# Attention, output projection and linear layer behind each chunk: turns and projections on TensorE in halves of two blocks

## The chip, the cores and the metric

One core of one Trainium2 chip runs the whole program. The metric is device time in microseconds of one execution; before the change three timed runs gave 453.71, 454.14 and 456.36 us, median 454.14.

## What is computed

The input is 2048 rows of 128 numbers. Attention has 16 heads over a shared latent of width 64, is causal, and a full softmax stands over the keys. Its output goes through `Wout`, is added to the input and normalised; a linear layer on fp8-rounded values follows, then a second residual and a second normalisation.

```
Q = (x @ Wq.T);  q_lat = Q @ q_to_latent;  latent_k, latent_v = x @ Wk_down.T, x @ Wv_down.T
attn = softmax(causal(q_lat @ latent_k.T / 8));  heads = (attn @ latent_v) @ v_up
x = layernorm(x + heads @ Wout.T)
x = layernorm(x + fp16(fp8(x)) @ fp16(fp8(weight)).T + bias)
```

## The kernel before

The 2048 rows are four chunks of 512 (`NC`, `CW`), each four blocks of 128 (`BC`, `BT`). A unit is one chunk of queries and one head, 64 in all; a unit of chunk c has 4(c + 1) key tiles. All key tiles in a row are 640 slots, and every engine's program is a loop over the same slots. In a slot TensorE issues one score tile (L880, keys by queries, into a bank `t_bank`), usually one max tile some slots ahead (L861, queries by keys, into one of four score banks `s_all`), and the four value matmuls of the tile six slots before (L887). ScalarE takes each score tile through the exponential (L727, `exp_tile`). VectorE (DVE) reduces the max tiles (L1134 and L1147) and so empties the score banks. POOL splits the maxima into three bf16 parts; TensorE turns these (L939, `turn_max`) and ScalarE copies them into the query rows (L740).

Four banks `t_bank` serve everything else. One of them holds the running values, so three go round: `borrow` gives each user the bank that has been free longest, in the order of the slots, and `claim` on TensorE waits until the user before has been read out. A score tile therefore waits for what was claimed three claims earlier.

Behind the first three chunks stands further work, put into the slots of the chunk after it by tables counted from `AFTER`: a turn of the heads (L948, `turn_heads`, f32), its copy on ScalarE (L746), the output projection (L959, `attend`, f32), its copy into `z` (L752), the residual and its statistics on POOL and DVE, a turn of the rounded result (L968, `turn_y`, bf16), its copy (L756), the linear layer (L979, `linear`) and its copy (L760). Each of the four is 16 matmuls of 32 columns in one slot, a whole bank of 512 columns and one copy of 512 columns: 12 such places in all. TURN_HEADS_AT is slots 81, 209 and 401, AFTER is 85, 213 and 405. The fourth chunk has code of its own behind the last slot (`..._half`), which already works in halves.

The sequence on TensorE in a slot, and on ScalarE:

```
PE:  score_tile, turn_max, (project_values), turn_heads, attend, turn_y, linear, max_tile, values
ACT: exp_tile, copy_max, (copy_values), copy_sums, copy_heads, copy_attention, copy_y, round_ffn
```

Of the kernel before, what the change touches and what calls it, by code (L numbers as in the profile page):

```python
# [5 lines left out]
def postln_block_kernel(nc, x, xT, wqT, wk_down, wv_down, q2lT, v_upT, woutT, ffn_wT, ffn_bias, out):  # L6
# [14 lines left out]
    BT = 128  # L21
# [104 lines left out]
    TURN_Y_AT = {g + 46: c for c, g in enumerate(AFTER)}  # L126
    LINEAR_AT = {g + 50: c for c, g in enumerate(AFTER)}
# [59 lines left out]
    with ExitStack() as ctx:  # L187
# [287 lines left out]
        def _(pool):  # L475
# [100 lines left out]
            def scale_heads(n):  # L576
# [3 lines left out]
                if c >= 2:  # L580
                    pool.wait_ge(heads_turned, c - 1)
# [32 lines left out]
            def add_f(c):  # L614
                pool.wait_ge(y_biased, c + 1)
                pool.wait_ge(ffn_rounded, c + 1)
# [49 lines left out]
        def _(act):  # L666
# [75 lines left out]
            def copy_heads(c):  # L742
                act.wait_ge(heads_turned, c + 1)
                if c >= 2:
                    act.wait_ge(attn_ready, c - 1)
                act.activation(heads_t[:, c % 2, :], used_bank(BANK_H[c])[:], ACT.Copy).then_inc(heads_copied, 1)  # L746
# [7 lines left out]
            def copy_y(c):  # L754
                act.wait_ge(y_turned, c + 1)
                act.activation(y_t[:, c % 2, :], used_bank(BANK_Y[c])[:], ACT.Copy).then_inc(y_copied, 1)  # L756

            def round_ffn(c):
                act.wait_ge(ffn_ready, c + 1)
                act.activation(flat(ring(f_h, c)), used_bank(BANK_F[c])[:], ACT.Copy).then_inc(ffn_rounded, 1)  # L760

            def copy_heads_half(a):
                act.wait_ge(heads_turned, HALVES + a + 1)
# [8 lines left out]
            def copy_y_half(a):  # L772
                act.wait_ge(y_turned, HALVES + a + 1)
# [3 lines left out]
            def round_ffn_half(a):  # L777
                act.wait_ge(ffn_ready, HALVES + a + 1)
# [31 lines left out]
        def _(pe):  # L810
# [132 lines left out]
            def turn_heads(c):  # L943
                bank = claim(BANK_H[c])
                pe.wait_ge(heads_scaled, 6 * (c + 1))
                for b in range(BC):
                    for m in range(0, BT, COL):
                        mm = pe.matmul(bank[m:m + COL, b * BT:(b + 1) * BT], heads_q[:, c % 2, b, m:m + COL], ident_f[:],  # L948
                                       start=True, stop=True)
                mm.then_inc(heads_turned, 1)  # L950

            def attend(c):
                bank = claim(BANK_ATTEND[c])
                pe.wait_ge(heads_copied, c + 1)
                pe.wait_ge(tail_loaded, 48)
                for b in range(BC):
                    for m in range(0, BT, COL):
                        i = queries(b, m)
                        mm = pe.matmul(bank[m:m + COL, b * BT:(b + 1) * BT], heads_t[:, c % 2, i:i + COL], wout_sb[:],  # L959
# [3 lines left out]
            def turn_y(c):  # L963
                bank = claim(BANK_Y[c])
                pe.wait_ge(y_rounded, c + 1)
                for b in range(BC):
                    for m in range(0, BT, COL):
                        mm = pe.matmul(bank[m:m + COL, b * BT:(b + 1) * BT], y8[:, place(c, b), m:m + COL], ident_b[:],  # L968
# [3 lines left out]
            def linear(c):  # L972
                bank = claim(BANK_F[c])
# [351 lines left out]
```

## Time and profile before

| | us |
|---|---|
| median of three runs | 454.14 |
| lowest and highest | 453.71, 456.36 |
| the profiled execution | 456.69 |
| its span, first to last instruction | 454.9 |
| around the span | 1.79 |

The span is that of the one profiled execution, and all rows below are of it. "PE" is TensorE's matmuls and "PEld" its weight loads, "DVE" is VectorE, "ACT" ScalarE. Line numbers (L880) are those of the kernel before. A row of the timeline gives the start, the time from the first start to the last end of the instructions merged in it, the engine, the line, what is written and read, the shapes, the count, and in brackets the idle time of the engine ahead of it with the one that ended it.

### The profile page before, as it was taken

What the parts mean: (1) busy time and instruction counts of PE and PEld (TensorE: products, weight loads), DVE (VectorE), ACT (ScalarE), POOL (GpSimd) and SP (SyncE); (2) the same over time, 40 slices, a digit from 0 to 9 for tenths busy, and PEclk for the clock granted to TensorE, in tenths of its full rate; (3) what the DMA queues carried; (4) which work ended last, traced back from release to release, by engine and by line L of the source; (5) the groups of instructions that cost most, each with busy time, mean ns of one, the idle gap of its engine ahead of it and who ended that gap; (6) DMA issues with size and microseconds to landing.
All of it is one profiled execution on the core that took longest, in us unless ns stands there. A gap on an engine that the chain in (4) does not pass through costs nothing.

```text
span 454.9 us, 24960 instructions
## 1 busy us (share of the span) xinstructions
PE 424.6 (93%) x10620; PEld 279.8 (62%) x10620; DVE 382.5 (84%) x865; ACT 384.1 (84%) x794; POOL 188.5 (41%) x533
## 2 busy tenths in 40 slices
PE   8899999898989999999999999899999999999971
PEld 4566656566656566666666675676666667766540
DVE  4698898898999989989899999799899999987017
ACT  3679988898989779898989897799989999999952
POOL 6666647659863321833531312216426112122111
PEclk9999999999999999999999999999999999999975
DMA  4554432212231300200202001000201000000000
GB/s 135 126 150 129 100 86 58 57 39 68 55 84 56 65 3 4 56 3 18 76 4 66 4 3 55 3 5 3 56 4 42 12 4 4 4 4 3 3 4 24
DMA packets 13167, 19.06 MB, mean 42 GB/s; under 512 B 2044, under 2 KB 9588, under 8 KB 13056
## 3 DMA queue, kind: packets, MB, share of 16 engines
q1 hardware_dynamic: 12408, 16.60, 13.8%
q8 instruction: 84, 1.38, 1.3%
q0 software_dynamic: 416, 0.70, 0.7%
q14 instruction: 27, 0.22, 0.2%
q10 hardware_dynamic: 232, 0.16, 0.1%
HBM read 11.63 MB, written 4.19 MB: 35 GB/s over the span
## 4 chain that ended last, share of the span: by engine, by line
PE 60%; DVE 14%; ACT 12%; issue 6%; POOL 4%; DMA 2%; SPq 1%; ACTq 0%; DVEq 0%; POOLq 0%
PE t_bank L880 19%; PE s_all L861 18%; PE t_bank L887 18%; ACT probs L727 8%; DVE tile_max L1134 8%; ACT q_aug L740 2%; DVE masked_scores L1147 2%; PE t_bank L939 1%; PE t_bank L827 1%; DMA q2l_sb<-in_q2lT 1%; DMA k_parts_dram<-k_parts 1%; PE s_all L865 1%; POOL probs L547 1%; DMA k_aug<-k_parts_dram 1%; PE t_bank L959 1%
## 5 line engine op out<-in xcount | busy, mean ns | idle before, releaser
L727 ACT ACTIVATE probs<-t_bank 128x512 f32<-128x512 f32 (+3 forms) x640 | 314.7, 537 | 41.1 <-PE t_bank L880 27.6
L880 PE MATMUL t_bank<-q_aug,k_aug 99*32 99x512 bf16 (+3 forms) x2560 | 244.7, 349 | 4.6 <-ACT z L752 1.5
L1134 DVE TENSOR_REDUCE tile_max<-s_all 128x2 f32<-128x1024 f32 x192 | 229.0, 1216 | 21.5 <-PE s_all L861 18.8
L861 PE MATMUL s_all<-k_aug,q_aug 72*32 72x512 bf16 (+3 forms) x2560 | 238.9, 349 | 6.8 <-DVE tile_max L1134 4.6
L887 PE MATMUL t_bank<-probs,v_head 128*32 128x128 f32 x4352 | 235.0, 272 | 3.8 <-POOL probs L547 3.1
L887 PEld LDWEIGHTS t_bank<-probs,v_head 128*32 128x32 f32 x4352 | 143.1, 110 | 65.2 <-issue 5.7
L861 PEld LDWEIGHTS s_all<-k_aug,q_aug 72*32 72x32 bf16 x2560 | 75.4, 96 | 45.0 <-DVE tile_max L1134 32.5
L880 PEld LDWEIGHTS t_bank<-q_aug,k_aug 99*32 99x32 bf16 x2560 | 75.7, 94 | 28.4 <-ACT q_aug L740 8.8
L1147 DVE CUSTOM_DVE_ANT_0 masked_scores<-s_all,mask 128x128 bf16<-128x128 f32 x192 | 85.0, 482 | 9.1 <-PE s_all L861 2.1
L547 POOL TENSOR_SCALAR_AFFINE_SELECT probs<-probs 128x512 f32<-128x512 f32 x64 | 40.8, 638 | 39.7 <-ACT probs L727 25.0
L535 POOL CAST max_parts<-neg_max 128x4 bf16<-128x4 f32 x63 | 12.3, 195 | 102.3 <-DVE neg_max L1153 102.0
L740 ACT ACTIVATE q_aug<-t_bank 3x512 bf16<-3x512 f32 x64 | 37.6, 587 | 3.3 <-PE t_bank L939 1.5
L574 POOL TENSOR_TENSOR sums<-sums,more_sums 128x128 f32<-128x128 f32 x24 | 11.0, 457 | 57.7 <-ACT sums L736 57.7
L1143 DVE TENSOR_REDUCE tile_max<-s_all 128x1 f32<-128x128 f32 (+1 forms) x64 | 28.6, 484 | 5.3 <-PE s_all L865 4.6
L939 PE MATMUL t_bank<-ident_b,max_parts 128*3 128x128 bf16 x256 | 24.9, 218 | 0.7 <-DVE max_parts L1165 0.5
L1172 DVE STREAM_TRANSPOSE turned<-sums 128x128 f32<-128x128 f32 x24 | 7.4, 309 | 20.6 <-POOL sums L574 20.5
L939 PEld LDWEIGHTS t_bank<-ident_b,max_parts 128*3 128x3 bf16 x256 | 17.2, 84 | 9.1 <-issue 1.3
L865 PE MATMUL s_all<-mask,ident_b 128*32 128x128 bf16 x256 | 16.2, 220 | 0.0
L527 POOL COPY v_head<-v_all 128x32 f32<-128x32 f32 (+3 forms) x64 | 16.1, 252 | 0.0
L1147 DVE DVE_READ_ACCUMULATOR2_ANT tile_max<- 128x1 f32 x192 | 15.9, 83 | 0.1
L541 POOL TENSOR_TENSOR max_parts<-max_rest,max_parts 128x4 bf16<-128x4 f32 x63 | 13.0, 207 | 5.0
L537 POOL TENSOR_TENSOR max_rest<-neg_max,max_parts 128x4 f32<-128x4 f32 x63 | 12.6, 201 | 5.3
(128 smaller groups left out, 237.1 us busy)
## 6 DMA issues: line engine op xcount, KB each, us to landing
q_aug<-q_parts_dram SPq DMA_DIRECT2D x14, 288.0 KB
k_aug<-k_parts_dram SPq DMA_DIRECT2D x42, 96.0 KB
k_aug<-k_aug SPq DMA_DIRECT2D x12, 108.0 KB
q_parts_dram<-q_parts SPq DMA_DIRECT2D x10, 128.0 KB, 2.6
k_parts_dram<-k_parts SPq DMA_DIRECT2D x10, 128.0 KB, 3.1
xT_sb<-in_xT SPq DMA_DIRECT2D x4, 256.0 KB, 3.4
x_sb<-in_x SPq DMA_DIRECT2D x16, 64.0 KB, 2.9
out<-z SPq DMA_DIRECT2D x3, 256.0 KB, 2.3
```

The costliest lines, as they stand in the source:

```text
L527: pool.tensor_copy(v_head[:, s, 0:n, b * D:(b + 1) * D], v_all[:, 0:n, h * D:(h + 1) * D]).then_inc(v_ready, 1)
L547: pool.affine_select(out=d, in_=d, compare_op=ALU.is_ge, fill=0.0, base=0, pattern=[[0, BC], [1, BT]], channel_multiplier=-1).then_inc(mas ...
L727: act.activation(probs[:, p + o:p + CW], used_bank(BANK_T[g])[:, o:CW], ACT.Exp).then_inc(t_exped, 1)
L740: act.activation(q_aug[MAX_ROW:MAXED, u % Q_RING, :], used_bank(BANK_M[u])[TURN_ROW:TURN_ROW + PARTS, :], ACT.Copy).then_inc(max_copied, 1)
L861: mm = pe.matmul(s_bank[i % S_RING][m:m + COL, 0:w], q_aug[0:ROWS, u % Q_RING, r * BT + m:r * BT + m + COL], keys, start=True, stop=c > 0)
L865: mm = pe.matmul(s_bank[i % S_RING][m:m + COL, w - BT:w], ident_b[:, m:m + COL], mask[:, CW - BT:], start=False, stop=True)
L880: mm = pe.matmul(bank[m:m + COL, o:CW], k_aug[0:MAXED, j // BC, h, j % BC * BT + m:j % BC * BT + m + COL], q_aug[0:MAXED, u % Q_RING, o:CW ...
L887: return pe.matmul(to, v_head[:, v_slot(UNITS[u][1]), g - F[u], :], probs[:, p:p + BT], start=start, stop=stop)
L939: mm = pe.matmul(bank[TURN_ROW:TURN_ROW + PARTS, r * BT:(r + 1) * BT], max_parts[:, u % M_RING, r, 0:PARTS], ident_b[:], start=True, stop= ...
L1134: dve.tensor_reduce(tile_max[:, u % M_RING, r:r + 2, cc], scores, AX.X, ALU.max).then_inc(s_reduced, 1)
L1143: dve.tensor_reduce(tile_max[:, u % M_RING, r, c:c + 1], s_bank[i % S_RING][:, 0:w], AX.X, ALU.max).then_inc(s_reduced, 1)
L1147: dve.tensor_tensor_reduce(masked_scores[:, r % 2, 0:w], s_bank[i % S_RING][:, 0:w], mask[:, CW - w:], 1.0, -3.0e38, ALU.add, ALU.max, til ...
```

## The change

Each of the 12 places becomes two halves of two blocks, 8 matmuls and a bank of its own each, of which 256 columns are used, and a copy of 256 columns each. The two halves stand two slots apart, those of the turn of the heads three. The first half of that turn stands one slot earlier than the whole stood, the second two later; the projection's halves stand one and three slots later; those of the turn of `y` and of the linear layer one slot earlier and one later. The projection waits for both copied halves of the heads, each half of the linear layer for its own half of `y`. The residual's addition on POOL moves two slots later in its table. Semaphores count halves.

```diff
-    TURN_HEADS_AT = {SUMS_AT[6 * c + 5] + 12: c for c in range(NC - 1)}
+    TURN_HEADS_AT = {SUMS_AT[6 * c + 5] + 11 + 3 * a: 2 * c + a for c in range(NC - 1) for a in range(2)}
-    ATTEND_AT = {g: c for c, g in enumerate(AFTER)}
-    ADD_X_AT = {g + 4: c for c, g in enumerate(AFTER)}
+    ATTEND_AT = {g + 1 + 2 * a: 2 * c + a for c, g in enumerate(AFTER) for a in range(2)}
+    ADD_X_AT = {g + 6: c for c, g in enumerate(AFTER)}
-    TURN_Y_AT = {g + 46: c for c, g in enumerate(AFTER)}
-    LINEAR_AT = {g + 50: c for c, g in enumerate(AFTER)}
+    TURN_Y_AT = {g + 45 + 2 * a: 2 * c + a for c, g in enumerate(AFTER) for a in range(2)}
+    LINEAR_AT = {g + 49 + 2 * a: 2 * c + a for c, g in enumerate(AFTER) for a in range(2)}
...
+        def half_of(tensor, n):
+            first = n // 2 % 2 * BC + n % 2 * 2
+            return tensor[:, first:first + 2]
...
             def add_x(c):
-                pool.wait_ge(attn_copied, c + 1)
+                pool.wait_ge(attn_copied, 2 * (c + 1))
...
+            def columns(n):
+                return slice(n % 2 * 2 * BT, (n % 2 + 1) * 2 * BT)
-            def copy_attention(c):
-                act.wait_ge(attn_ready, c + 1)
+            def copy_attention(n):
+                c = n // 2
+                act.wait_ge(attn_ready, n + 1)
                 if c >= 2:
                     act.wait_ge(stored[c - 2], 16)
-                act.activation(flat(ring(z, c)), used_bank(BANK_ATTEND[c])[:], ACT.Copy).then_inc(attn_copied, 1)
+                act.activation(flat(half_of(z, n)), used_bank(BANK_ATTEND[n])[:, 0:2 * BT], ACT.Copy).then_inc(attn_copied, 1)
...
-            def turn_heads(c):
-                bank = claim(BANK_H[c])
-                pe.wait_ge(heads_scaled, 6 * (c + 1))
-                for b in range(BC):
+            def turn_heads(n):
+                bank = claim(BANK_H[n])
+                pe.wait_ge(heads_scaled, 6 * (n // 2 + 1))
+                for b in range(2):
                     for m in range(0, BT, COL):
-                        mm = pe.matmul(bank[m:m + COL, b * BT:(b + 1) * BT], heads_q[:, c % 2, b, m:m + COL], ident_f[:],
-                                       start=True, stop=True)
+                        mm = pe.matmul(bank[m:m + COL, b * BT:(b + 1) * BT], heads_q[:, n // 2 % 2, n % 2 * 2 + b, m:m + COL],
+                                       ident_f[:], start=True, stop=True)
                 mm.then_inc(heads_turned, 1)
-            def attend(c):
-                bank = claim(BANK_ATTEND[c])
-                pe.wait_ge(heads_copied, c + 1)
+            def attend(n):
+                bank = claim(BANK_ATTEND[n])
+                pe.wait_ge(heads_copied, 2 * (n // 2 + 1))
...
-            def linear(c):
-                bank = claim(BANK_F[c])
-                pe.wait_ge(y_copied, c + 1)
+            def linear(n):
+                bank = claim(BANK_F[n])
+                pe.wait_ge(y_copied, n + 1)
```

`copy_heads`, `copy_y`, `round_ffn` and `turn_y` change in the same way, and the code behind the last slot waits for `2 * HALVES` in place of `HALVES` on the semaphores that now count halves.

TensorE behind the third chunk, before, from the score tile of slot 400 (the number behind `t_bank` is the bank; `heads_q` into `t_bank` is the turn of the heads, `s_all` a max tile, `probs,v_head` values):

```order
L880 MATMUL t_bank3<-q_aug,k_aug 32x512 x4
L861 MATMUL s_all<-k_aug,q_aug 32x512 x4
L887 MATMUL t_bank1<-probs,v_head 32x128 x4
L880 MATMUL t_bank2<-q_aug,k_aug 32x512 x4
L948 MATMUL t_bank0<-ident_f,heads_q 32x128 x16
L861 MATMUL s_all<-k_aug,q_aug 32x512 x4
```

The same place now:

```order
L891 MATMUL t_bank1<-q_aug,k_aug 32x512 x4
L959 MATMUL t_bank3<-ident_f,heads_q 32x128 x8
L872 MATMUL s_all<-k_aug,q_aug 32x512 x4
L898 MATMUL t_bank2<-probs,v_head 32x128 x4
L891 MATMUL t_bank0<-q_aug,k_aug 32x512 x4
L872 MATMUL s_all<-k_aug,q_aug 32x512 x4
```

The first half of the turn now stands ahead of the max tile of slot 400, the whole stood behind the score tile of slot 401.

TensorE a few slots on, before, from the score tile of slot 405 (`wout_sb,heads_t` is the projection, `max_parts` a turned maximum):

```order
L880 MATMUL t_bank3<-q_aug,k_aug 32x512 x4
L959 MATMUL t_bank2<-wout_sb,heads_t 32x128 x16
L861 MATMUL s_all<-k_aug,q_aug 32x512 x4
L887 MATMUL t_bank1<-probs,v_head 32x128 x2
L939 MATMUL t_bank0<-ident_b,max_parts 3x128 x4
L880 MATMUL t_bank3<-q_aug,k_aug 32x512 x4
L861 MATMUL s_all<-k_aug,q_aug 32x512 x4
L887 MATMUL t_bank1<-probs,v_head 32x128 x4
L880 MATMUL t_bank2<-q_aug,k_aug 32x512 x4
```

And now, from the same slot:

```order
L891 MATMUL t_bank3<-q_aug,k_aug 32x512 x4
L872 MATMUL s_all<-k_aug,q_aug 32x512 x4
L898 MATMUL t_bank2<-probs,v_head 32x128 x2
L950 MATMUL t_bank0<-ident_b,max_parts 3x128 x4
L891 MATMUL t_bank1<-q_aug,k_aug 32x512 x4
L970 MATMUL t_bank3<-wout_sb,heads_t 32x128 x8
L872 MATMUL s_all<-k_aug,q_aug 32x512 x4
L898 MATMUL t_bank2<-probs,v_head 32x128 x4
L891 MATMUL t_bank0<-q_aug,k_aug 32x512 x4
```

The projection stood ahead of the turned maximum and its bank was the one of the second score tile behind; now the maximum comes first, and that tile takes the maximum's bank.

ScalarE in the same slots, before (`q_aug` is the copied maximum, `z` the projection's copy):

```order
L740 ACTIVATE q_aug<-t_bank0 3x512
L752 ACTIVATE z<-t_bank2 128x512
L727 ACTIVATE probs<-t_bank3 128x512
L727 ACTIVATE probs<-t_bank2 128x512
L727 ACTIVATE probs<-t_bank0 128x512
```

And now:

```order
L746 ACTIVATE q_aug<-t_bank0 3x512
L733 ACTIVATE probs<-t_bank1 128x512
L763 ACTIVATE z<-t_bank3 128x256
L733 ACTIVATE probs<-t_bank0 128x512
L733 ACTIVATE probs<-t_bank1 128x512
L763 ACTIVATE z<-t_bank3 128x256
```

An exponential now stands between the maximum's copy and the first half of z, and two between the halves.

## Rows read from the trace of the kernel before

**Rows 1.** Head of the page: busy time, share of the span, instructions.
```profile
PE 424.6 (93%) x10620; PEld 279.8 (62%) x10620; DVE 382.5 (84%) x865; ACT 384.1 (84%) x794; POOL 188.5 (41%) x533
```
**Rows 2.** Windows: length, busy PE, PEld, DVE, ACT, POOL, granted clock, DMA, GB/s.
```profile
70.00:84.00 14.00, 12.62 (x352) 9.07 (x348) 11.51 (x34) 11.16 (x23) 9.41 (x25) 1.00 0.17 47
160.00:180.00 20.00, 19.70 (x516) 13.65 (x508) 17.31 (x36) 17.05 (x33) 4.58 (x14) 1.00 0.01 3
285.00:298.00 13.00, 11.94 (x324) 8.29 (x316) 10.01 (x22) 9.93 (x19) 2.90 (x7) 1.00 0.02 4
```
**Rows 3.** Timeline of TensorE behind the first chunk, slots 80 to 87.
```profile
74.92 0.24 PE L861 MATMUL s_all<-k_aug,q_aug 72*32 72x128 bf16 x4 [0.56 <-DVE tile_max L1134]
...
75.21 0.39 PE L880 MATMUL t_bank<-q_aug,k_aug 99*32 99x512 bf16 x4
75.43 1.04 PE L948 MATMUL t_bank<-ident_f,heads_q 128*32 128x128 f32 x32
76.30 0.28 PE L861 MATMUL s_all<-k_aug,q_aug 72*32 72x256 bf16 x4
...
78.50 1.05 PE L959 MATMUL t_bank<-wout_sb,heads_t 128*32 128x128 f32 x32
...
79.59 0.22 PE L939 MATMUL t_bank<-ident_b,max_parts 128*3 128x128 bf16 x1
...
81.36 0.24 PE L880 MATMUL t_bank<-q_aug,k_aug 99*32 99x128 bf16 x4 [0.82 <-ACT z L752]
```
**Rows 4.** Timeline of TensorE behind the second chunk, slots 208 and 213.
```profile
161.98 0.24 PE L861 MATMUL s_all<-k_aug,q_aug 72*32 72x128 bf16 x4 [0.20 <-DVE tile_max L1134]
...
165.62 0.33 PE L880 MATMUL t_bank<-q_aug,k_aug 99*32 99x384 bf16 x3
166.05 1.08 PE L959 MATMUL t_bank<-wout_sb,heads_t 128*32 128x128 f32 x32
```
**Rows 5.** Timeline of TensorE behind the third chunk, slots 400 and 407.
```profile
287.89 0.40 PE L861 MATMUL s_all<-k_aug,q_aug 72*32 72x512 bf16 x4 [0.35 <-DVE tile_max L1134]
...
294.70 0.40 PE L880 MATMUL t_bank<-q_aug,k_aug 99*32 99x512 bf16 x4 [0.71 <-ACT z L752]
```
**Rows 6.** Timeline of TensorE at three bf16 turns and linear layers.
```profile
112.28 0.41 PE L979 MATMUL t_bank<-w_q,y_t 128*32 128x128 bf16 x16 [0.21 <-ACT q_aug L740]
...
194.91 0.39 PE L880 MATMUL t_bank<-q_aug,k_aug 99*32 99x512 bf16 x4
195.41 0.41 PE L968 MATMUL t_bank<-ident_b,y 128*32 128x128 bf16 x16
...
324.72 0.40 PE L880 MATMUL t_bank<-q_aug,k_aug 99*32 99x512 bf16 x4
325.17 0.41 PE L979 MATMUL t_bank<-w_q,y_t 128*32 128x128 bf16 x16
```
**Rows 7.** Timeline of ScalarE behind the first chunk.
```profile
75.71 0.60 ACT L727 ACTIVATE probs<-t_bank 128x512 f32<-128x512 f32 x1 [0.65 <-PE t_bank L880]
...
80.09 0.59 ACT L740 ACTIVATE q_aug<-t_bank 3x512 bf16<-3x512 f32 x1 [0.82 <-PE t_bank L939]
80.70 0.60 ACT L752 ACTIVATE z<-t_bank 128x512 f32<-128x512 f32 x1
```
**Rows 8.** Copies of the heads, whole and half: ns min/median/max, first and last start.
```profile
L746 ACT ACTIVATE heads_t<-t_bank x3: 597/597/598, 76.6 to 289.7; 128x512 f32<-128x512 f32 x3
L765 ACT ACTIVATE heads_t<-s_all x2: 384/384/384, 440.3 to 441.2; 128x256 f32<-128x256 f32 x2
```
**Rows 9.** Timeline of VectorE behind the first projection.
```profile
79.81 1.23 DVE L1134 TENSOR_REDUCE tile_max<-s_all 128x2 f32<-128x1024 f32 x1 [1.00 <-PE s_all L861]
```

More of the change, by code:

```diff
@@ L740, in copy_max, with copy_heads, copy_y, round_ffn @@
                 act.activation(q_aug[MAX_ROW:MAXED, u % Q_RING, :], used_bank(BANK_M[u])[TURN_ROW:TURN_ROW + PARTS, :], ACT.Copy).then_inc(max_copied, 1)
[L742 to L749 removed]
+            def columns(n):
+                return slice(n % 2 * 2 * BT, (n % 2 + 1) * 2 * BT)
+            def copy_heads(n):
+                c = n // 2
+                act.wait_ge(heads_turned, n + 1)
+                if c >= 2:
+                    act.wait_ge(attn_ready, 2 * (c - 1))
+                act.activation(heads_t[:, c % 2, columns(n)], used_bank(BANK_H[n])[:, 0:2 * BT], ACT.Copy).then_inc(heads_copied, 1)
+            def copy_attention(n):
+                c = n // 2
+                act.wait_ge(attn_ready, n + 1)
                 if c >= 2:
                     act.wait_ge(stored[c - 2], 16)
[L752 to L760 removed]
+                act.activation(flat(half_of(z, n)), used_bank(BANK_ATTEND[n])[:, 0:2 * BT], ACT.Copy).then_inc(attn_copied, 1)
+            def copy_y(n):
+                act.wait_ge(y_turned, n + 1)
+                act.activation(y_t[:, n // 2 % 2, columns(n)], used_bank(BANK_Y[n])[:, 0:2 * BT], ACT.Copy).then_inc(y_copied, 1)
+            def round_ffn(n):
+                act.wait_ge(ffn_ready, n + 1)
+                act.activation(flat(half_of(f_h, n)), used_bank(BANK_F[n])[:, 0:2 * BT], ACT.Copy).then_inc(ffn_rounded, 1)
             def copy_heads_half(a):
[L763 removed]
+                act.wait_ge(heads_turned, 2 * HALVES + a + 1)
                 w = slice(2 * BT * a, 2 * BT * (a + 1))
@@ L950, in turn_heads @@
                 mm.then_inc(heads_turned, 1)
-            def attend(c):
-                bank = claim(BANK_ATTEND[c])
-                pe.wait_ge(heads_copied, c + 1)
+            def attend(n):
+                bank = claim(BANK_ATTEND[n])
+                pe.wait_ge(heads_copied, 2 * (n // 2 + 1))
                 pe.wait_ge(tail_loaded, 48)
-                for b in range(BC):
+                for b in range(2):
                     for m in range(0, BT, COL):
-                        i = queries(b, m)
-                        mm = pe.matmul(bank[m:m + COL, b * BT:(b + 1) * BT], heads_t[:, c % 2, i:i + COL], wout_sb[:],
+                        i = queries(n % 2 * 2 + b, m)
+                        mm = pe.matmul(bank[m:m + COL, b * BT:(b + 1) * BT], heads_t[:, n // 2 % 2, i:i + COL], wout_sb[:],
@@ L960, in attend, with turn_y @@
                                        start=True, stop=True)
                 mm.then_inc(attn_ready, 1)
[L963 to L966, printed above, removed]
+            def turn_y(n):
+                bank = claim(BANK_Y[n])
+                pe.wait_ge(y_rounded, n // 2 + 1)
+                for b in range(2):
                     for m in range(0, BT, COL):
-                        mm = pe.matmul(bank[m:m + COL, b * BT:(b + 1) * BT], y8[:, place(c, b), m:m + COL], ident_b[:],
+                        mm = pe.matmul(bank[m:m + COL, b * BT:(b + 1) * BT], half_of(y8, n)[:, b, m:m + COL], ident_b[:],
@@ L969, in turn_y @@
                                        start=True, stop=True)
                 mm.then_inc(y_turned, 1)
-            def linear(c):
-                bank = claim(BANK_F[c])
-                pe.wait_ge(y_copied, c + 1)
+            def linear(n):
+                bank = claim(BANK_F[n])
+                pe.wait_ge(y_copied, n + 1)
                 pe.wait_ge(weights_ready, WEIGHT_STEPS)
-                for b in range(BC):
+                for b in range(2):
                     for m in range(0, BT, COL):
-                        i = b * BT + m
-                        mm = pe.matmul(bank[m:m + COL, b * BT:(b + 1) * BT], y_t[:, c % 2, i:i + COL], w_q[:],
+                        i = (n % 2 * 2 + b) * BT + m
+                        mm = pe.matmul(bank[m:m + COL, b * BT:(b + 1) * BT], y_t[:, n // 2 % 2, i:i + COL], w_q[:],
```

16 lines of the change are left out of this document (8 added, 8 removed).

## The prediction

> **What bounds the kernel now.** I read the head of the page first: TensorE is busy 93% of the span, VectorE and ScalarE 84% each [rows 1]. That is an average, so I went to the table of windows over the places that the change touches. Around the first and the third set of turns and projections TensorE is idle 1.38 of 14 us and 1.06 of 13 us; around the second only 0.30 of 20 us [rows 2]. The granted clock is 1.00 in all three, the 2.4 GHz level, so the clock plays no part. ScalarE and VectorE have 2 to 3 us of idle time in each of these windows. So TensorE's queue sets the pace there, and what can be won is time in which that queue stood still at a wait.
>
> Then I read the timeline of TensorE through each place, for pauses. One reading aid: a 512-column group of four matmuls is recorded as 0.39 us, but the next group starts 0.22 us after it (75.21 to 75.43) [rows 3]. An idle time that the profile prints is therefore 0.39 - 0.22 = 0.17 us shorter than the issue time lost. With that the losses are:
> - In the slot where the change puts the first half of each turn, the max matmul waits for VectorE (DVE) to empty a score bank: 0.56 + 0.17 = 0.73 us in the first chunk [rows 3], 0.20 + 0.17 = 0.37 in the second [rows 4], 0.35 + 0.17 = 0.52 in the third [rows 5].
> - Behind the projection: 0.82 + 0.17 = 0.99 us in the first chunk [rows 3], 0.71 + 0.17 = 0.88 in the third [rows 5]. In the second the projection itself starts late: 165.62 + 0.165 (a 384-column group, three quarters of 0.22) is 165.79, and it starts at 166.05, 0.26 late [rows 4].
> - At the bf16 turn and the linear layer: 0.21 + 0.17 = 0.38 us in the first chunk; in the second 195.41 - 194.91 - 0.22 = 0.28; in the third 325.17 - 324.72 - 0.22 = 0.23 [rows 6].
>
> Why the 0.99 and the 0.88? The projection shares its slot with the last diagonal values and a turned maximum (slots 85 and 405). ScalarE sits idle 0.82 us for the maximum, which queues behind all 16 projection matmuls, copies it at 80.09, then copies z until 81.30; the second score tile behind the projection needs z's bank and starts at 81.36 [rows 3, 7].
>
> **The change part by part.** Arithmetic on TensorE stays: 16 matmuls become 8 and 8, each with its own claim of a bank. DVE and POOL keep their instructions in order. What changes is position and the copies.
>
> Turns of the heads, f32. Sixteen matmuls hold the queue 76.30 - 75.43 = 0.87 us [rows 3], so a half holds it 0.435. The first half now stands behind the score tile one slot earlier, ahead of the max matmul that waits for DVE anyway. It fits into 0.73 and 0.52 wholly, into 0.37 up to that. Gain 0.435 + 0.37 + 0.435 = 1.24 us. The second half stays on the path; it only moves. The heads themselves are there in time, since POOL scales the last of them four slots ahead.
>
> Projection. It leaves the slot of the turned maximum. In the first chunk that maximum starts at 79.59 and its copy ends at 80.09 + 0.59 = 80.68, 1.09 us after [rows 3, 7]. The tile that takes this bank is now two score tiles on; between lie a score tile (0.11 to 0.22), half a projection (0.435), a max and a value group (0.22 each): 0.98 to 1.1 us. So some 0.0 to 0.1 us is late in place of 0.99 or 0.88. In the second chunk the projection no longer takes the maximum's bank; the 0.26 goes. Gain 0.99 + 0.26 + 0.88 = 2.13 us; what is late next is in the allowance below.
>
> The bf16 turn and the linear layer. A tile's bank comes back 0.50 (75.21 to the exponential at 75.71) + 0.60 (the exponential) + 0.06 (z ends 81.30, the tile starts 81.36) = 1.16 us after its score tile starts [rows 3, 7]. Where a turned maximum lies between, the half that claims behind it (third chunk: slot 454) stands 0.22 x 4 = 0.88 to 1.1 us behind that start, one group more where the maximum holds its columns up: 0.06 to 0.28 us late, in place of 0.38, 0.28 and 0.23 = 0.89. I take 0.5 for the three together: gain 0.4 us.
>
> Twelve more claims. Three banks go round between tiles, so a score tile behind a bf16 half finds its bank two slots and the half old (a slot is three groups of 0.22, so 0.66): 1.31 + 0.11 = 1.42 us against 1.16 needed, 0.26 to spare; behind an f32 half 1.31 + 0.435 = 1.75. With no backlog on ScalarE that costs nothing. The trace has no claim in this place, so bounds: nothing, or 0.28 us each as just worked out (3.4 us for 12). A claim can even pay, where the tile behind would have waited elsewhere; the pauses above are counted already, so I bound that side by the second halves of the turns, 0.435 us in each of three chunks. I take 0.05 us each, near the lower end because nothing here has a backlog: cost 0.6 us.
>
> ScalarE. A 512-column copy takes 0.597 us, a 256-column one 0.384 [rows 8]: 2 x 0.384 - 0.597 = 0.171 us more for each of 12, 2.05 us in all. A window of rows 2 holds two such copies, 0.34 us, against ScalarE's idle 2.84, 2.95 and 3.07 us there: I cost it at nothing; without that cover it is 2.05 us. The Trainium skill ("Perfetto Trace Analysis", Optimizing Scalar/DVE Operations) says that grouping into larger operations helps throughput if the engine is saturated, while an unsaturated engine that causes bubbles elsewhere may finish sooner with its instructions broken up. By the first half of that rule the 2.05 us would be lost; by the second it is hidden, as the idle times just given have it.
>
> Behind that, the residual's addition on POOL waits for both halves of z; its place in the queue stays, and for z in the third chunk POOL waits already. The statistics on DVE stand six slots behind the first half. Cost nothing.
>
> Sum: 1.24 + 2.13 + 0.4 - 0.6 = 3.17, say 3.1 us. Against the profiled execution's own 456.69 us (span 454.9 and 1.79 around it) this makes 453.6. That execution is 2.55 us above the median of the timed runs, 454.14, with the same instructions; against the median the prediction is 451.0.
>
> **The rivals.**
> 1. The gain is given back to DVE: with the pauses gone the max matmuls meet banks that VectorE has not emptied. For it: the pauses in front of the first halves are such waits. Against it: DVE itself is idle 1.00 us behind the first projection, for want of tiles, and 2.5 to 3 us in each window of rows 2 [rows 2, 9]. If it holds, the projection's 2.13 is lost again and 0.8 to 1.0 of the rest stays: about 453.3.
> 2. Slower: ScalarE becomes the pace. It decides from the point where its backlog passes the 0.26 us of spare bank time; one extra copy of 0.384 in front of an exponential does that, if it falls beside a turned maximum. Then the 2.05 us of copies are on the path, nothing is won at the projection, and the turn's 1.24 goes against the allowance: about 454.14 + 2.05 = 456.2; with 0.28 at each of 12 claims as well, 459.6. Against it: ScalarE's idle time.
> 3. More is won: the second halves of turns and the projections' halves also fall into waits for DVE, since 0.435 fits where 0.87 did not. Three second turns give 1.3 us, and with no claim costing anything 0.6 more: 451.0 - 1.9 = 449.1. For it: DVE nearly keeps pace with TensorE in these stretches. Against it: few more waits of that size are seen there.
>
> **How the numbers follow.** My forecast 0.62, rival 1 0.18, rival 2 0.08, rival 3 0.12. The forecast's own spread is 450.0 to 452.5, by the bounds on the linear layer and by the timed runs, which lie up to half a per cent apart. The range takes in rival 1 and most of rival 3: 449.3 to 454.6. One per cent, 4.5 us, is about what a measurement of this kernel can tell from no change. Faster by more than that is below 449.6: most of rival 3, and a little of the forecast, 0.13. Slower by more is above 458.7: the far end of rival 2, 0.03. The rest, 0.84, is within 1%.
>
> **What would show it.** In the profile after, the first half of each f32 turn should start in the slot where TensorE waited for DVE, and that idle time should shrink to 0.1 to 0.3 us. No score tile should wait 0.7 to 0.8 us for z. TensorE's idle time in the first and third window should fall by about 1 us each, while its busy time stays. ScalarE's busy time should grow by about 2 us or less. The prediction is wrong if score tiles or halves wait 0.2 us or more for exponentials at most of the 24 claims, if the waits for DVE grow by as much as those for ScalarE shrink, or if the time falls below 449.3.

## The result, and the profile after

The changed kernel takes 453.73 us in the median of 20 runs (451.18 to 455.21); the kernel before, run beside it, 455.58 (453.4 to 458.24). The ratio is 0.9951 with an interval of 0.9933 to 0.9969: 2.2 us faster (1.4 to 3.1), inside one per cent. (The ratio is estimated from the single runs; it is not the quotient of the two medians.) The forecast was 3.1 us, a ratio of 0.9932: just beyond that interval. The forecast time, 451.0 us, counted from 454.14, the median of three earlier runs; beside the changed kernel the kernel before took 455.58. So 1.4 of the 2.7 us between 451.0 and 453.73 are that starting point, and the rest is gain that did not come.

The head of the page after answers to [rows 1]; TensorE's busy time is the same, the span is 2.9 us shorter:

```profile
PE 424.4 (94%) x10620; PEld 280.1 (62%) x10620; DVE 383.3 (85%) x865; ACT 384.7 (85%) x806; POOL 188.6 (42%) x533
```

The windows that answer to [rows 2] (length, busy PE, PEld, DVE, ACT, POOL, granted clock, DMA share, GB/s):

```profile
70.00:84.00 14.00, 13.88 (x376) 9.91 (x372) 12.43 (x39) 12.76 (x28) 10.79 (x27) 1.00 0.16 47
160.00:180.00 20.00, 19.86 (x520) 13.98 (x516) 17.48 (x43) 17.87 (x38) 4.85 (x14) 1.00 0.02 4
285.00:298.00 13.00, 12.90 (x348) 9.29 (x344) 11.04 (x17) 11.02 (x23) 4.32 (x13) 1.00 0.01 3
```

TensorE's idle time fell from 1.38 to 0.12 us in the first window and from 1.06 to 0.10 in the third. That looks like more than was asked for, and misleads: a wait shorter than the 0.17 us by which a record overlaps the next group is not idle time at all. So the changes have to be read from starts. In the table of TensorE's waits (what it waits for, total us, times, longest), before:

```profile
PE s_all L861 <- DVE tile_max L1134: 4.6, 13, 0.6
PE t_bank L880 <- ACT z L752: 1.5, 2, 0.8
```

and after:

```profile
PE s_all L872 <- DVE tile_max L1145: 3.5, 10, 0.5
PE t_bank L990 <- issue: 0.4, 1, 0.4
```

Three waits for VectorE and both waits for z are gone, as forecast; a pause inside a linear layer is new, which waits for nothing that the profile shows ("issue").

**A table by stretches.** Between slots 64 and 480 the starts of the exponentials repeat from one execution to the next within some 0.02 us, except where TensorE pauses for "issue". The start of the program and its end do not repeat so. I therefore took from the timeline of ScalarE the start of the exponentials of slots 64, 80, 96 and so on, and their differences, in us (columns: 64 to 480 in all; 80 to 96, 204 to 228 and 400 to 416 hold the turns of the heads and the projections of the three chunks; 120 to 144, 252 to 276 and 448 to 464 the bf16 turns and linear layers):

```
                 64-480  80-96 204-228 400-416 120-144 252-276 448-464
before           278.09  12.78  17.65   12.86   15.99   15.58   10.40
after            276.66  11.71  17.29   11.79   16.11   15.71   11.19
again            276.38  11.70  17.29   11.79   16.08   15.67   10.75
attention_halves 275.53  11.70  17.29   11.79   15.95   15.54   10.40
linear_halves    279.66  12.80  17.65   12.86   16.67   15.67   11.13
clear_claims     276.43  11.75  17.32   11.75   16.47   15.62   10.66
moved_whole      275.64  11.56  17.31   11.70   16.25   15.57   10.41
turn_moved       276.51  12.16  17.27   12.34   15.96   15.54   10.40
split_copies     279.23  12.86  17.65   12.92   16.89   15.58   10.45
attention_far    276.65  11.45  17.20   11.64   17.41   15.54   10.40
linear_moved     277.66  12.79  17.65   12.85   15.64   15.51   10.36
norm_later       278.04  12.78  17.65   12.85   15.95   15.55   10.40
all_moves        274.76  11.56  17.31   11.68   15.59   15.42   10.34
all_and_bias     274.83  11.56  17.31   11.68   15.71   15.42   10.32
```

In the row "after" the attention part gains 1.07 + 0.36 + 1.07 = 2.50 us and the linear part loses 0.12 + 0.13 + 0.79 = 1.04.

**Where the gain came short.** TensorE after, first chunk (start, us, engine, line, written and read, shapes, count):

```profile
73.31 0.40 PE L891 MATMUL t_bank<-q_aug,k_aug 99*32 99x512 bf16 x4
73.63 0.65 PE L959 MATMUL t_bank<-ident_f,heads_q 128*32 128x128 f32 x16
74.28 0.24 PE L872 MATMUL s_all<-k_aug,q_aug 72*32 72x128 bf16 x4
...
77.95 0.28 PE L891 MATMUL t_bank<-q_aug,k_aug 99*32 99x256 bf16 x3
78.33 0.64 PE L970 MATMUL t_bank<-wout_sb,heads_t 128*32 128x128 f32 x16
...
79.73 0.40 PE L891 MATMUL t_bank<-q_aug,k_aug 99*32 99x512 bf16 x4
79.95 0.62 PE L970 MATMUL t_bank<-wout_sb,heads_t 128*32 128x128 f32 x16
```

(An f32 half is 8 products and 16 records.) The first half of the turn stands where TensorE had waited for VectorE. The second half of the projection starts 0.22 us after its score tile (79.73 to 79.95), at once. The first does not: the score tile, 256 columns, ends its issue 0.11 us after 77.95, at 78.06, and the half starts at 78.33, 0.27 late, with no idle time printed. ScalarE there:

```profile
77.18 1.10 ACT L733 ACTIVATE probs<-t_bank 128x512 f32<-128x512 f32 x2 [0.20 <-PE t_bank L891]
78.30 0.59 ACT L746 ACTIVATE q_aug<-t_bank 3x512 bf16<-3x512 f32 x1
```

The two exponentials end at 77.18 + 1.10 = 78.28; 0.05 later the half starts. Its bank is that of the score tile ahead of the turned maximum, three claims back (score tile, turned maximum, score tile, half), and that tile's exponential is the second of the two. The same in the third chunk:

```profile
290.05 0.38 PE L891 MATMUL t_bank<-q_aug,k_aug 99*32 99x512 bf16 x3
290.54 0.64 PE L970 MATMUL t_bank<-wout_sb,heads_t 128*32 128x128 f32 x16
```

Here 290.05 + 0.22 = 290.27, and the half starts at 290.54. Six halves stand in this pattern: both first halves just shown; three of the linear part (109.84 to 110.11, 192.59 to 192.87, 321.47 to 321.74), each 0.27 or 0.28 us late; and the second half of the turn of the second chunk, which follows the turned maximum itself:

```profile
162.16 0.39 PE L950 MATMUL t_bank<-ident_b,max_parts 128*3 128x128 bf16 x4
162.44 0.64 PE L959 MATMUL t_bank<-ident_f,heads_q 128*32 128x128 f32 x16
```

The score tile ahead is through at 162.16, and the half starts 0.28 later. Here only the last 0.06 us are a wait for the exponential, which ends at 162.39: the maximum's four products start 0.055 us apart, so that the half was due at 162.38. The chunk loses the 0.28 us all the same, since before the change products of the next tiles started beside those of this maximum (from 164.30 on), and now they queue behind the half. The six places make 1.64 us together. And in the linear layer of the third chunk:

```profile
323.01 0.39 PE L891 MATMUL t_bank<-q_aug,k_aug 99*32 99x512 bf16 x4
323.25 0.29 PE L990 MATMUL t_bank<-w_q,y_t 128*32 128x128 bf16 x5
323.95 0.24 PE L990 MATMUL t_bank<-w_q,y_t 128*32 128x128 bf16 x3 [0.42 <-issue]
```

The half stops in its middle: five products, and 0.70 us after the first of them the other three.

### The profile page after: what moved, and what is told of

It reads as the page before. It is cut to its first block, busy times and chain, and to the rows that moved or that the text cites. A ratio compares the mean times of both kernels' runs of the same rounds, so it can differ in the third digit from the quotient of the medians.

```text
span 452.0 us, 24986 instructions
## 1 busy us (share of the span) xinstructions
PE 424.4 (94%) x10620; PEld 280.1 (62%) x10620; DVE 383.3 (85%) x865; ACT 384.7 (85%) x806; POOL 188.6 (42%) x533
## 3 DMA queue, kind: packets, MB, share of 16 engines
q8 instruction: 84, 1.38, 1.3%
## 4 chain that ended last, share of the span: by engine, by line
PE 63%; DVE 13%; ACT 11%; issue 5%; POOL 3%; DMA 2%; SPq 1%; ACTq 0%; DVEq 0%; POOLq 0%
PE t_bank L891 20%; PE t_bank L898 19%; PE s_all L872 19%; ACT probs L733 9%; DVE tile_max L1145 7%; ACT q_aug L746 2%; DVE masked_scores L1158 2%; PE t_bank L950 1%; DMA k_parts_dram<-k_parts 1%; PE t_bank L838 1%; DMA q2l_sb<-in_q2lT 1%; PE s_all L876 1%; PE t_bank L970 1%; PE t_bank L959 1%; DMA k_aug<-k_parts_dram 1%
```

## The experiments

All times below are medians; a ratio is to runs of the kernel before on the same chip, and "the stretches" are the table above.

**The change once more, its two parts, and its claims moved.** `again` is the changed kernel. `attention_halves` has only the turns of the heads and the projections in halves, `linear_halves` only the bf16 turns and the linear layers. `clear_claims` has all, with the six waiting halves a slot away from that pattern:

```diff
-    TURN_HEADS_AT = {SUMS_AT[6 * c + 5] + 11 + 3 * a: 2 * c + a for c in range(NC - 1) for a in range(2)}
+    TURN_HEADS_AT = {SUMS_AT[6 * c + 5] + 11 + 2 * a: 2 * c + a for c in range(NC - 1) for a in range(2)}
-    ATTEND_AT = {g + 1 + 2 * a: 2 * c + a for c, g in enumerate(AFTER) for a in range(2)}
+    ATTEND_AT = {g + (1 if c == 1 else 2) + 2 * a: 2 * c + a for c, g in enumerate(AFTER) for a in range(2)}
-    TURN_Y_AT = {g + 45 + 2 * a: 2 * c + a for c, g in enumerate(AFTER) for a in range(2)}
-    LINEAR_AT = {g + 49 + 2 * a: 2 * c + a for c, g in enumerate(AFTER) for a in range(2)}
+    TURN_Y_AT = {g + (46 if c == 1 else 45) + 2 * a: 2 * c + a for c, g in enumerate(AFTER) for a in range(2)}
+    LINEAR_AT = {g + 50 + 2 * a: 2 * c + a for c, g in enumerate(AFTER) for a in range(2)}
```

> The changed kernel unaltered. Theory A (claims): six halves claim the bank of the score tile that stands just ahead of a turned maximum, and each waits about 0.27 us for that tile's exponential; the rest of the kernel gains by position. Theory C (chance): the pause of 0.70 us in the middle of the last half of the linear layer, which the profile after shows, belongs to that one execution. By A the six waits stand here again at 0.25 to 0.30 us each. By C the pause is gone or elsewhere; if it belongs to the program, 0.6 to 0.8 us stand at the same half again. The ratio to the kernel before is 0.994 to 0.997 either way.

Measured: 453.93 us, ratio 0.9948 (0.9915 to 0.9982). Every stretch of the attention part is the same within 0.01 us, and the six places are there again: theory A holds. The last stretch is 10.75 in place of 11.19: the pause in the linear layer came at the same product, but took 0.14 us in place of 0.58. So 0.44 us of the loss in "after" was that one execution's; another pause of the kind came elsewhere (0.21 us, between the stretches listed). The linear part costs 0.09 + 0.09 + 0.35 = 0.53 us here, 0.39 without the 0.14.

> Halves for the turn of the heads and the projection alone; the bf16 turn and the linear layer stay whole, where they stood. Theory A: the attention part gave 1.07 + 0.36 + 1.07 = 2.5 us and the other part cost 0.3, so this is 2.5 us faster than before, ratio 0.9945. Theory B (copies): what the forecast missed are the extra copies on ScalarE, 0.171 us each; six of them, 1.0 us, are gone here, so this is about 3.2 us faster than before, ratio 0.993.

Measured: 453.72 us, 0.9943 (0.9922 to 0.9964); 64 to 480 falls by 2.56 us, as theory A had it and not B (3.2). The attention part makes the whole gain.

> Halves for the bf16 turn and the linear layer alone; the turn of the heads and the projection stay whole, where they stood. Theory A: three waits of 0.27 us and some smaller ones come in place of 0.38, 0.28 and 0.23, so 0 to 0.4 us slower than before, ratio 1.0000 to 1.0009. Theory B: six extra copies, 1.0 us slower, ratio 1.0023.

Measured: 457.25 us, 1.0015 (0.9989 to 1.0041); 64 to 480 grows by 1.57 us. Two pauses for "issue" are most of it: in the stretch 120 to 144 TensorE starts at 114.60 what was due at 114.02, in 448 to 464 at 328.41 what was due at 327.82, 0.58 and 0.59 us. Without them the three linear stretches lose 0.10 + 0.09 + 0.14 = 0.33 us. Halving the linear part wins nothing.

> The change with the halves moved by a slot where one claimed the bank of the score tile just ahead of a turned maximum: the projection one slot later behind the first and third chunk, the second half of the turn of the heads one slot earlier, the bf16 turn one slot later behind the second chunk, the linear layer one slot later everywhere. Same claims, same copies. Theory A: the six waits of 0.27 us go, 1.6 us faster than the change, 3.5 to 3.9 us faster than before, ratio 0.9915 to 0.9925. Theory B: the copies are the same, so the time is that of the change, ratio 0.995.

Measured: 454.29 us, 0.9947 (0.9926 to 0.9969); 64 to 480 is 276.43, not 1.6 us under the change. The waits had only moved. TensorE and ScalarE of this run, first chunk:

```profile
77.29 0.23 PE L891 MATMUL t_bank<-q_aug,k_aug 99*32 99x128 bf16 x3
77.73 0.65 PE L970 MATMUL t_bank<-wout_sb,heads_t 128*32 128x128 f32 x16 [0.21 <-ACT q_aug L746]
```
```profile
75.31 1.76 ACT L733 ACTIVATE probs<-t_bank 128x512 f32<-128x512 f32 x3
77.09 0.59 ACT L746 ACTIVATE q_aug<-t_bank 3x512 bf16<-3x512 f32 x1
77.70 0.55 ACT L733 ACTIVATE probs<-t_bank 128x256 f32<-128x256 f32 x2
```

One slot later the half claims the maximum's own bank and waits for its copy, which ends at 77.68; it starts at 77.73 and was due at 77.35, 0.38 us late. ScalarE works without a gap from 75.31 to 78.25. My theory that the pattern alone was the fault fell: in both places, one tile and two behind a turned maximum, a further claim waits for ScalarE's row of exponentials and that copy of 0.59 us.

**Is it halving or the place?** `moved_whole` is the kernel before with whole turns, projections and copies, and other slots; `turn_moved` has the first of these lines alone:

```diff
-    TURN_HEADS_AT = {SUMS_AT[6 * c + 5] + 12: c for c in range(NC - 1)}
-    ATTEND_AT = {g: c for c, g in enumerate(AFTER)}
-    ADD_X_AT = {g + 4: c for c, g in enumerate(AFTER)}
+    TURN_HEADS_AT = {SUMS_AT[6 * c + 5] + 11: c for c in range(NC - 1)}
+    ATTEND_AT = {g + (1 if c == 1 else 2): c for c, g in enumerate(AFTER)}
+    ADD_X_AT = {g + 6: c for c, g in enumerate(AFTER)}
```

> The kernel before with whole turns, projections and copies, only moved: the turn of the heads one slot earlier (ahead of the max tile that waits for VectorE), the projection behind the turned maximum (two slots later, one in the second chunk). All changes are of the trace, between slots 64 and 480, against the kernel before. Theory A (the gain comes from the place, not from halving): the whole turn of 0.87 us fits into the waits for VectorE by 0.73, 0.37 and 0.52 us, and the projection's 2.13 us go less 0.2 to 0.4 for each claim near the maximum: -2.0 to -3.1 us, as much as the halves of the attention part alone (-2.6). Rival H (halving is needed, since a whole projection and its 0.60 us copy beside a turned maximum hold up the second score tile behind them again): -1.0 to 0 us.

> The kernel before with one change: the whole turn of the heads (16 matmuls, one copy of 512 columns) one slot earlier, ahead of the max tile that waits for VectorE; the projection stays where it was. Against the kernel before, between slots 64 and 480. Theory A (the wait covers the turn whole): -0.73, -0.37 and -0.52 in the three chunks, -1.3 to -1.7 us together. Rival (the turn pushes the max tiles and so VectorE back, and they give it back before the next unit): 0 to -0.6 us.

Measured: `moved_whole` 453.48 us, 0.9931 (0.9908 to 0.9955); the three attention stretches fall by 1.22 + 0.34 + 1.16 = 2.72 us, no less than with halves (2.50). In 120 to 144 a pause for "issue" costs it 0.26 us, so that 64 to 480 shows 2.45. `turn_moved` 453.22 us, 0.9953 (0.9929 to 0.9976), its stretches by 0.62 + 0.38 + 0.52 = 1.52 us, against waits of 0.73, 0.37 and 0.52 on the evidence of [rows 3 to 5]. TensorE there, the whole turn in place of the wait:

```profile
72.24 0.40 PE L880 MATMUL t_bank<-q_aug,k_aug 99*32 99x512 bf16 x4
72.56 1.08 PE L948 MATMUL t_bank<-ident_f,heads_q 128*32 128x128 f32 x32
73.46 0.24 PE L861 MATMUL s_all<-k_aug,q_aug 72*32 72x128 bf16 x4
```

Theory A holds: the place wins it, and halving is not needed. The projection's move is then worth 2.72 - 1.52 = 1.20 us; behind the first and third chunk it too waits for the maximum's copy, as in `clear_claims`, and behind the second for an exponential that stands behind that copy.

**What ScalarE's copies cost.** `split_copies` is the kernel before with each of the 12 copies cut in two, TensorE unchanged; the semaphore counts behind the second piece alone:

```diff
-                act.activation(heads_t[:, c % 2, :], used_bank(BANK_H[c])[:], ACT.Copy).then_inc(heads_copied, 1)
+                act.activation(heads_t[:, c % 2, 0:2 * BT], used_bank(BANK_H[c])[:, 0:2 * BT], ACT.Copy)
+                act.activation(heads_t[:, c % 2, 2 * BT:CW], used_bank(BANK_H[c])[:, 2 * BT:CW], ACT.Copy).then_inc(heads_copied, 1)
```

> The kernel before with TensorE unchanged and each of the 12 copies on ScalarE cut into two of 256 columns, which by the rows before costs 0.171 us each, 2.05 in all. Theory S (ScalarE's own row of work sets the pace where a tile waits for a copy: behind the two projections and at the six bf16 places, where a copy of 0.6 us is added for 0.22 us on TensorE): 0.17 us each at those eight, +0.9 to +1.4 us between slots 64 and 480, nothing at the three f32 turns. Theory C (the copies are covered by ScalarE's idle time): 0 to +0.3 us. Rival B (all of it is on the path): +1.9 to +2.1 us.

Measured: 456.95 us, 1.0004 (0.9977 to 1.0032). 64 to 480 grows by 1.14 us, of which 0.90 in the stretch 120 to 144, where this row stands:

```profile
112.20 0.38 PE L884 MATMUL t_bank<-q_aug,k_aug 99*32 99x512 bf16 x2
113.08 0.39 PE L884 MATMUL t_bank<-q_aug,k_aug 99*32 99x512 bf16 x2 [0.50 <-issue]
```

The second pair was due 0.11 us after the first and came 0.88 after it: 0.77 us is a pause for "issue". What is left, 1.14 - 0.77 = 0.37 us, is a fifth of the 2.05 us of the copies: 0.08 and 0.06 us behind the two projections, 0.05 at the last linear layer, 0.13 in the stretch 120 to 144, the rest outside those listed. Theory S is too high, theory C near. ScalarE is not the pace on average; it is in the 2 or 3 us behind a turned maximum.

**Farther from the maximum.** `attention_far` puts the projection's halves five and seven slots behind AFTER; its linear part is whole, as before the change (the new lines alone):

```diff
+    TURN_HEADS_AT = {SUMS_AT[6 * c + 5] + 11 + (5 if c == 1 else 3) * a: 2 * c + a for c in range(NC - 1) for a in range(2)}
+    ATTEND_AT = {g + 5 + 2 * a: 2 * c + a for c, g in enumerate(AFTER) for a in range(2)}
+    ADD_X_AT = {g + 9: c for c, g in enumerate(AFTER)}
+    STATS_AT = {g + 12 + 5 * t: (c, t) for c, g in enumerate(AFTER) for t in range(BC)}
+    AGGR_AT = {g + 14 + 5 * t: (c, t) for c, g in enumerate(AFTER) for t in range(BC)}
```

> Attention part in halves as in the run attention_halves, linear part whole as before; the projection's halves stand five and seven slots behind AFTER (one and three in the change), the second half of the second chunk's turn two slots later, the residual's addition and the first statistics two to three slots later. Theory A (a claim waits because it is near a turned maximum, whose copy of 0.59 us puts ScalarE behind; some four tiles on it has caught up): the waits of 0.2 to 0.3 us go in three places and the time between slots 64 and 480 falls by 3.0 to 3.6 us against the kernel before (2.56 in attention_halves). Rival M (each half's extra claim and copy costs that much wherever it stands): -2.2 to -2.7 us. A wait of VectorE for z would show as a loss at the statistics.

Measured: 455.20 us, 0.9985 (0.9952 to 1.0018). The attention stretches fall by 1.33 + 0.45 + 1.22 = 3.00 us, half a microsecond more than with the change, and the first projection starts at once (score tile 83.42, half 83.64):

```profile
83.42 0.40 PE L891 MATMUL t_bank<-q_aug,k_aug 99*32 99x512 bf16 x4
83.64 0.62 PE L970 MATMUL t_bank<-wout_sb,heads_t 128*32 128x128 f32 x16
```

So theory A holds for the claims, at the low end of what I expected. But 64 to 480 falls by 1.44 us only, since 120 to 144 grew by 1.42 us (in it a pause for "issue" of TensorE's weight loads, 0.43 us as printed). TensorE's pause for the masked probabilities, before and here:

```profile
104.72 0.43 PE L887 MATMUL t_bank<-probs,v_head 128*32 128x128 f32 x8 [0.81 <-POOL probs L547]
```
```profile
107.13 0.43 PE L898 MATMUL t_bank<-probs,v_head 128*32 128x128 f32 x8 [1.83 <-POOL probs L553]
```

The statistics two slots later made POOL's normalisations later (ahead of them POOL waits 1.75 us for VectorE's moments, 0.86 before), and the masking queues behind the third of them. POOL before, and the same two here:

```profile
103.27 0.80 POOL L602 TENSOR_SCALAR y<-z,mv,rstd 128x128 f32<-128x128 f32 x1
104.02 0.65 POOL L547 TENSOR_SCALAR_AFFINE_SELECT probs<-probs 128x512 f32<-128x512 f32 x1
```
```profile
105.67 0.80 POOL L608 TENSOR_SCALAR y<-z,mv,rstd 128x128 f32<-128x128 f32 x1
106.43 0.65 POOL L553 TENSOR_SCALAR_AFFINE_SELECT probs<-probs 128x512 f32<-128x512 f32 x1
```

I had forecast a wait of VectorE at the statistics; the loss is at POOL, one station on.

**The linear layer elsewhere.** `linear_moved` is the kernel before with `TURN_Y_AT` at AFTER + 44 (47 in the second chunk) and `LINEAR_AT` at AFTER + 52 (51), whole.

> The kernel before with the bf16 turn and the linear layer whole, only moved to places two to four slots from any turned maximum. Theory S (the loss is ScalarE's: a copy of 0.6 us against 0.22 us on TensorE leaves 0.38 us at each, wherever it stands): between slots 64 and 480 the time stays within 0.25 us of the kernel before. Rival X (the loss comes from the turned maximum beside it, so the pauses of 0.38, 0.28 and 0.23 us go): -0.6 to -0.9 us.

Measured: 455.04 us, 0.9975 (0.9948 to 1.0003); 64 to 480 falls by 0.43 us, 0.35 of it in the first chunk, whose pause of 0.38 us is gone; in the second and third a wait of 0.24 and 0.27 us remains at one claim each. Neither theory: the place mattered in one chunk of three. In the other two the new place is still within reach of the maximum's copy: TensorE starts 0.05 us after the end of an exponential (194.16 and 194.21, 324.37 and 324.42) that is the first or second behind that copy in ScalarE's row.

**POOL's row of work.** `norm_later` moves the last two normalisations behind the masking; `all_moves` joins that to `moved_whole` and the moved linear layer (in the second chunk one slot later than in `linear_moved`); `all_and_bias` moves the bias too:

```diff
-    NORM_AT = {g + 31 + 2 * t: (c, t) for c, g in enumerate(AFTER) for t in range(BC)}
+    NORM_AT = {g + (31, 33, 37, 38)[t]: (c, t) for c, g in enumerate(AFTER) for t in range(BC)}
...
-    TURN_Y_AT = {g + 46: c for c, g in enumerate(AFTER)}
-    LINEAR_AT = {g + 50: c for c, g in enumerate(AFTER)}
+    TURN_Y_AT = {g + (48 if c == 1 else 44): c for c, g in enumerate(AFTER)}
+    LINEAR_AT = {g + 52: c for c, g in enumerate(AFTER)}
...
-    ADD_BIAS_AT = {g + 42: c for c, g in enumerate(AFTER)}
+    ADD_BIAS_AT = {g + 53: c for c, g in enumerate(AFTER)}
```

> The kernel before with one change on POOL, none on the other engines' orders: the last two of the four normalisations behind each chunk stand in slots AFTER + 37 and 38 in place of 35 and 37. In the first chunk the masking of a unit's probabilities then stands ahead of the third normalisation (0.80 us). In the run attention_far, where the statistics came two slots later, TensorE's pause for these probabilities grew from 0.81 to 1.83 us as printed. Theory P (POOL's row of work sets the end of that pause): the pause falls to 0 to 0.1 us as printed and the time between slots 64 and 480 falls by 0.6 to 0.8 us. Rival Q (the probabilities are late for another reason, such as the exponentials): 0 to -0.2 us. If the rounding of y behind it is then late, the bf16 turn waits and it is a loss of up to 0.8.

Measured: 455.45 us, 0.9989 (0.9967 to 1.001); 64 to 480 as before (278.04). The pause of 0.81 us is gone, and slots 120 to 128 are 0.80 us shorter; but at the next mask stands a new one, and slots 128 to 136 give 0.76 back:

```profile
107.69 0.43 PE L887 MATMUL t_bank<-probs,v_head 128*32 128x128 f32 x8 [0.89 <-POOL probs L547]
```
```profile
105.35 1.70 POOL L611 TENSOR_TENSOR y<-y,bias_sb 128x128 f32<-128x128 f32 x4
107.00 0.64 POOL L547 TENSOR_SCALAR_AFFINE_SELECT probs<-probs 128x512 f32<-128x512 f32 x1
```

POOL, 41% busy over the span, bounds this stretch: the four additions of the bias now stand ahead of the mask.

> The kernel before with whole turns, projections, linear layers and copies, and four tables changed: turn of the heads and projection as in moved_whole, the bf16 turn at AFTER + 44 (48 in the second chunk) and the linear layer at AFTER + 52, the normalisations as in norm_later. If the gains add up: -2.8 (moved_whole without its chance pause) - 0.4 (linear_moved) - 0.7 = -3.9 us between slots 64 and 480, and a median of 452 to 453 us, below both kernels. If they overlap (each only fills a wait that the other had left): -2.5 to -3.2 us.

Measured: 452.08 us, 0.9917 (0.9885 to 0.995); 64 to 480 falls by 3.33 us: 2.74 in the attention stretches and 0.62 in the linear ones. My sum of 3.9 counted 0.7 us for `norm_later`, which gives nothing by itself; without it the parts add up within 0.2 us (2.72 + 0.43 = 3.15).

> The kernel of all_moves with one more change: POOL adds the bias in slot AFTER + 53 in place of AFTER + 42, so that its four additions (1.70 us) no longer stand ahead of the masking of the next unit's probabilities, where norm_later gave back what it had won (TensorE's pause for probabilities: gone at the first mask, 0.89 us as printed at the next). Theory P (POOL's row of work bounds this stretch, and it has 0.9 us idle behind it): that pause falls to 0 to 0.2 us as printed and the time between slots 64 and 480 falls by 0.6 to 0.9 us more than in all_moves, to -3.9 to -4.2 us against the kernel before; median about 451.5 us. Rival (the pause moves on to the third mask): -3.1 to -3.5 us, as all_moves.

Measured: 452.36 us, 0.9934 (0.991 to 0.9958); 64 to 480 falls by 3.26 us. The pauses for POOL at the first two masks are both gone:

```profile
104.74 0.64 POOL L547 TENSOR_SCALAR_AFFINE_SELECT probs<-probs 128x512 f32<-128x512 f32 x1
...
109.08 0.63 POOL L547 TENSOR_SCALAR_AFFINE_SELECT probs<-probs 128x512 f32<-128x512 f32 x1 [0.74 <-ACT probs L727]
```
```profile
110.32 0.39 PE L880 MATMUL t_bank<-q_aug,k_aug 99*32 99x512 bf16 x2 [0.86 <-issue]
```

POOL now waits for the third mask's probabilities, but TensorE pauses 0.86 us for "issue" in the same stretch, and the total is that of `all_moves`. Whether the 0.8 us show without that pause is open. Both kernels are below the kernel before; their intervals overlap that of the change, so that they are faster than it is read from the stretches (274.8 against 276.4 to 276.7), not from the medians.

## Why the prediction came out as it did

- **Turns of the heads (1.24 us).** Right as to the place. What the first halves won by themselves no run separates; the whole turn, moved, won 1.52 us, more than the halves were to win. The pause was the resource, not the half.
- **Projection (2.13 us).** The waits for z went, as said. "Some 0.0 to 0.1 us is late" was wrong: I had looked at the tile behind the maximum's bank and not at the half itself, which claims the bank of the score tile three claims before it and started 0.27 us late in two chunks. The second chunk's 0.26 went, and came back at the second half of its turn (0.28).
- **Twelve more claims (0.05 us each, 0.6 us).** This is the step that failed. I took the lower end of 0 to 0.28 us for all, "because nothing here has a backlog". Behind a turned maximum ScalarE has one. At three of the attention part's six claims the loss is 0.27, 0.27 and 0.28 us, 0.82 together, where I had priced all six at 0.3. With it that part's sum closes: 1.24 + 2.13 - 0.82 = 2.55 us, and 2.50 was measured, against 3.07 forecast. The other three of this kind belong to the next point.
- **bf16 turn and linear layer (a gain of 0.4 us, 0.1 with its six claims).** This failed too, in sign: a loss of 0.3 to 0.5 us, shown by `linear_halves` and `again`. Three claims in the bad place took 0.82 us where I had counted 0.5, and smaller latenesses of 0.05 to 0.12 us stand at four more tiles.
- **ScalarE (2.05 us at nothing).** Near: `split_copies` shows 0.37 us. The Trainium skill ("Perfetto Trace Analysis", Optimizing Scalar/DVE Operations) advises larger operations for a saturated engine and smaller ones where an unsaturated engine causes bubbles. The trace agrees with the first half where ScalarE works without a gap: behind the two projections the cut copies cost 0.08 and 0.06 us. The second half is not seen here: with halves, each copied by itself, the attention stretches fell by 2.50 us, with whole copies in nearby slots by 2.72. `split_copies` is no test of it, since there nothing could start before the second piece.
- **Residual and statistics at nothing.** Right for the change. Two slots further, in `attention_far`, the same chain cost 1 us, through POOL.
- **Rivals.** Nothing was given back to VectorE (its waits fell from 4.6 to 3.5 us). ScalarE did not become the pace throughout, but what rival 2 began with, a backlog beside a turned maximum, came at six places. The further gain of rival 3 did not come with the halves. The sum with the measured terms, 2.5 - 0.4 = 2.1 us, lies within the timed 1.4 to 3.1. That the time itself, 453.73 us, lies inside the stated range says little: the range takes in rival 1 (453.3) too, and the forecast's own spread, 450.0 to 452.5, does not hold it.

## What to carry to other kernels

Where a few buffers go round, price an added claim at its own place: go back as many claims as there are buffers and ask when that one is read out; the price here was nothing to 0.1 us at most places, and 0.27 (up to 0.38 in `clear_claims`) behind a copy that holds the reader up. Before cutting work into halves, try the whole in the slot where its engine already waits. When a pause is taken away, look at the queue of the next engine behind it, also one that is 41% busy: POOL moved a pause of 0.8 us from one mask to the next.

## What was not expected of the hardware

Executions repeat the middle of this program within about 0.02 us by stretches, while whole runs scatter by 4 us. The scatter comes from the ends and from pauses for "issue". The longer of those took 0.38 to 0.86 us each as printed; three of the rows above stop in the middle of a group of matmuls. They come in one execution and not, or shorter, in the next, but not anywhere: counted in matmuls from the start of the program, the 12 pauses of more than 0.1 us between slots 64 and 480 of the 14 profiles stand at four places, the 2597th to 2599th matmul (six), the 3102nd or 3103rd (two), the 6009th (one) and the 7782nd to 7785th (three). The likeliest cause is that TensorE's instructions arrive late, and the traces fit it. The profile's queue q8 carries instructions in 84 packets of 16 KB (packets, MB, share of 16 engines):

```profile
q8 instruction: 84, 1.38, 1.3%
```

Each of the 12 pauses ends 1.27 to 1.65 us after the end of such a packet, always the 20th, 24th, 47th or 61st by place, and that packet had started 6.5 to 8.8 us after the one before it, where 5.1 is the median. No run moved these packets, so this is a match in time and not a test. And near the end, where TensorE is no longer full (busy 2.55 of the 4 us from 434 to 438 before, 1.64 and 1.37 in the changed kernel's two executions), the granted clock falls to the lower level at times that differ: at 438.75 us before, at 438.94 and 443.74 after. The last two of the page's 40 slices read 7 and 5 before,

```profile
PEclk9999999999999999999999999999999999999975
```

and 9 and 5 after:

```profile
PEclk9999999999999999999999999999999999999995
```

From slot 480 to the end the kernel before took 114.12 us in its profiled execution, the changed one 113.30 and 112.93 in its two, though none of the changed places lies there: 0.8 to 1.2 us between single profiles that are not the change's.
